# Count matrices kept in DRAM in two chunked layouts instead of one plain layout

## Chip, cores and metric

One NeuronCore of a Trainium2 chip runs the whole program. The metric is the device time of one execution in microseconds, lower is better.

## What is computed

Four graph networks are applied one after the other to x (1250 nodes, 768 features), each as x = x + network(relu(layernorm(x))): two attention convolutions, two GCN layers, two wider attention layers, and at last three relational convolutions. Only the last matters here. With 20000 edges (src, dst), each of one of three types:

```python
def rgcn_conv(h, src, dst, edge_type, w_rel, w_root, bias):
    xw = jnp.einsum('nd,rde->rne', h, w_rel)
    msg = xw[edge_type, src]
    onehot = jax.nn.one_hot(edge_type, NUM_REL, dtype=h.dtype)
    count = jax.ops.segment_sum(onehot, dst, num_segments=num_nodes)
    inv = jnp.where(count > 0, 1.0 / jnp.maximum(count, 1.0), 0.0)
    msg = msg * inv[dst, edge_type][:, None]
    agg = jax.ops.segment_sum(msg, dst, num_segments=num_nodes)
    return agg + h @ w_root + bias
h = jnp.concatenate([x, node_emb[node_type]], axis=-1)
h = jax.nn.relu(rgcn_conv(h, src, dst, edge_type, w_rel1, w_root1, b1))
h = jax.nn.relu(rgcn_conv(h, src, dst, edge_type, w_rel2, w_root2, b2))
h = jax.nn.relu(rgcn_conv(h, src, dst, edge_type, w_rel3, w_root3, b3))
```

## The kernel before

**Counting.** `count_matrices` turns the edge list into three matrices of 1250 x 1250 numbers: how many edges of type r run from node s to node d. They stand in `k.counts`, uint16, as [125 partitions, 10 blocks of sources, 3 relations, 1250 destinations]. TensorE makes them in 25 tiles of 50 destinations (`TILES`, `J`); ScalarE copies each tile from PSUM and raises `acc_free`, which starts at 2. SP waits until a fifth of the tiles is copied and stores the 250 finished columns of each relation to `k.c_dram`, a DRAM tensor [relation, 125, 10, 1250] (lines 162 to 166, four times three stores). A block ends with all engines together. `finish_counts` then stores the last fifth (line 397), sends the degrees through DRAM to get them as columns (lines 399 and 401, `deg`), computes 1/degree on VectorE, and builds an attention mask on TensorE and ScalarE (lines 459 to 463). Its last wait on SP is for all count stores, so nothing after it begins earlier; then the first layer norm begins.

**The last convolution.** `convolve` with tag `p7` runs its three layers as a fixed list of steps that every engine walks through (`schedule`). A layer is done in groups of output columns (384, 256, 256; then 384, 384 twice). A group has, per relation, a step V and four or five steps A, and once some steps R (the root weights). V multiplies h by the relation's weights and leaves the product in `v_hi` and `v_lo`. A step A multiplies one chunk of the count matrix with it. The first two layers work turned (line 3245, chunks of 312, 312, 312 and 314 destinations), the third, called natural, has the nodes on the partitions (line 3243, five chunks of 250). There are 90 steps A.

The way of a chunk: ScalarE issues its load (`load_counts`, line 2995) from `c_dram` into one of the two slots of `c16`, at the beginning of the step A two chunks earlier; a slot is free when its five pairs of blocks have been turned into fp32r by ScalarE (`stage`, line 3012), into seven slots `c_st` that TensorE reads. In the last layer and its last relation `rows_io` on SP loads the rows of x (line 2895) and stores the output rows (line 2898), two buffers each; VectorE's line 3124 adds x to the result. SP also loads weights (line 2854) and scale rows (line 2865). GpSimd splits the weights in a high and a low part (lines 2951, 2953). If some count were too large for one fp32r number a branch (`rests`) would add the rest; with these inputs it is not taken.

The convolution of the second network (`p3`) reads its counts from SBUF (`k.ctot`), not from DRAM.

## Time and profile before

| | before |
|---|---|
| time, median of 3 runs | 3787.44 us (3786.38 to 3789.44) |
| the profiled execution | 3790.86 us, span 3789.1 us |
| TensorE busy | 3237.3 us, 85% |
| VectorE, ScalarE, GpSimd busy | 45%, 31%, 15% |
| SP's DMA queue (q1) | 177127 packets, 165.62 MB, 16.3% of 16 engines |
| ScalarE's DMA queue (q10) | 112950 packets, 65.63 MB, 6.3% |
| counting and finish_counts | up to 218 us |
| last convolution | from 2181 us on |

A row of a timeline says when an instruction began and how long it took, and in brackets how long its engine had been idle before it and what ended that. A row of the DMA view counts the packets of one queue in a stretch, their bytes, and the time that they took as a share of sixteen engines: five engines always busy are 31%. A row by stretch gives the busy time of an engine there and the TensorE clock that was granted, where 1.00 is 2.4 GHz.

### The profile page before, as it was taken

To read this page: it belongs to the slowest core of one execution; us is meant where nothing else is said; L and a number is where in the kernel's file an instruction comes from. 1 tells how busy PE (TensorE), PEld (TensorE's weight loads), DVE (VectorE), ACT (ScalarE), POOL (GpSimd) and SP (SyncE) were. 2 spreads that over 40 slices of the span, in tenths; PEclk is the share of its full clock that TensorE was granted. 3 is DMA by queue.
4 is the path that set the end of the run, shared out by engine and by line. 5 is a ranking of instruction groups with operands and counts; after the bars stand their busy time and mean duration, and the time that the engine had idled before them with its cause. 6 is when DMAs were issued, how large, how long until landed. Compare 5 with 4: busy or idle time off the path is not lost. (4 is left out here: it accounts for less than half of the span.)

```text
span 3789.1 us, 54302 instructions
## 1 busy us (share of the span) xinstructions
PE 3237.3 (85%) x21324; PEld 3073.0 (81%) x21324; DVE 1711.7 (45%) x3362; ACT 1161.4 (31%) x2078; POOL 550.0 (15%) x695
## 2 busy tenths in 40 slices
PE   7756786787996779993978979999999999999898
PEld 7746775685995768882975579999999999999898
DVE  6766876753323786646766712212231212311212
ACT  3352332324433322323423412222241212312222
POOL 0001000011110551112420021011121112111110
PEclk9958887797997889995989989999999999999999
DMA  2221201132112221102132132233321323122312
GB/s 81 62 38 27 51 9 22 47 97 71 37 57 79 64 37 50 47 25 81 55 78 86 48 79 66 68 88 84 92 80 51 86 54 86 53 59 68 98 55 70
DMA packets 290385, 235.39 MB, mean 62 GB/s; under 512 B 116598, under 2 KB 276284, under 8 KB 290077
## 3 DMA queue, kind: packets, MB, share of 16 engines
q1 hardware_dynamic: 177127, 165.62, 16.3%
q10 hardware_dynamic: 112950, 65.63, 6.3%
q8 instruction: 198, 3.24, 0.4%
q14 instruction: 110, 0.90, 0.1%
HBM read 197.25 MB, written 33.96 MB: 61 GB/s over the span
## 5 line engine op out<-in xcount | busy, mean ns | idle before, releaser
L3184 PE MATMUL psum<-p_w_hi,h_lo 128*125 128x384 f32 (+1 forms) x1680 | 533.8, 318 | 42.1 <-POOL p_w_lo L2953 31.9
L3185 PE MATMUL psum<-p_w_lo,h_hi 128*125 128x384 f32 (+1 forms) x1680 | 531.5, 316 | 0.0
L3187 PE MATMUL psum<-p_w_hi,h_hi 128*125 128x384 f32 (+1 forms) x1680 | 531.1, 316 | 0.0
L3245 PE MATMUL psum<-p_c_st,p_v_lo 125*128 125x312 f32 (+1 forms) x1800 | 512.1, 310 | 17.2 <-ACT p_c_st L3012 17.2
L2332 PE MATMUL psum<-v,g_e 125*125 125x193 f32 (+4 forms) x2320 | 425.1, 342 | 102.9 <-DVE g_e L2132 102.8
L3245 PE MATMUL psum<-p_c_st,p_v_hi 125*128 125x312 f32 (+1 forms) x1800 | 510.5, 309 | 0.0
L2332 PEld LDWEIGHTS psum<-v,g_e 125*125 125x125 f32 x2320 | 383.9, 201 | 135.5 <-DVE g_e L2132 58.9
L3012 ACT CAST p_c_st<-p_c 125x624 fp32r<-125x624 uint16 (+2 forms) x450 | 285.8, 679 | 397.8 <-DMA p_c<-c_dram 218.8
L3094 DVE TENSOR_TENSOR p_v_lo<-psum,p_v_hi 125x384 fp32r<-125x384 f32 (+1 forms) x210 | 109.1, 520 | 550.3 <-ACT p_v_hi L3028 550.3
L3184 PEld LDWEIGHTS psum<-p_w_hi,h_lo 128*125 128x125 f32 x1680 | 316.3, 188 | 47.6 <-POOL p_w_lo L2953 29.6
L3245 PEld LDWEIGHTS psum<-p_c_st,p_v_lo 125*128 125x128 f32 x1800 | 339.0, 191 | 19.3 <-ACT p_c_st L3012 19.2
L2951 POOL CAST p_w_hi<-p_w_raw 128x384 fp32r<-128x384 f32 (+1 forms) x212 | 99.3, 469 | 1674.3 <-PE psum L3187 591.2
L3245 PEld LDWEIGHTS psum<-p_c_st,p_v_hi 125*128 125x128 f32 x1800 | 339.7, 191 | 0.2
L3185 PEld LDWEIGHTS psum<-p_w_lo,h_hi 128*125 128x125 f32 x1680 | 316.8, 189 | 0.0
L3187 PEld LDWEIGHTS psum<-p_w_hi,h_hi 128*125 128x125 f32 x1680 | 316.5, 188 | 0.0
L3028 ACT CAST p_v_hi<-psum 125x384 fp32r<-125x384 f32 (+1 forms) x210 | 94.4, 450 | 659.6 <-PE psum L3187 403.1
L3243 PE MATMUL psum<-p_v_lo,p_c_st 125*125 125x384 f32 (+1 forms) x900 | 271.2, 323 | 23.8 <-ACT p_c_st L3012 23.8
L3243 PE MATMUL psum<-p_v_hi,p_c_st 125*125 125x384 f32 (+1 forms) x900 | 270.1, 321 | 0.0
L1737 PE MATMUL psum<-p_w_hi,p_l_lo 128*125 128x256 f32 (+2 forms) x972 | 169.2, 317 | 84.1 <-DVE p_l_lo L1547 82.9
L1737 PEld LDWEIGHTS psum<-p_w_hi,p_l_lo 128*125 128x125 f32 (+1 forms) x972 | 144.4, 199 | 98.9 <-DVE p_l_lo L1547 93.1
L3150 DVE TENSOR_TENSOR p_tmp<-psum,p_scale 128x312 f32<-128x312 f32 (+1 forms) x130 | 62.8, 483 | 320.1 <-PE psum L3245 320.1
L2953 POOL TENSOR_TENSOR p_w_lo<-p_w_raw,p_w_hi 128x384 fp32r<-128x384 f32 (+1 forms) x212 | 193.3, 912 | 17.0
(288 smaller groups left out, 5756.7 us busy)
## 6 DMA issues: line engine op xcount, KB each, us to landing
p_c<-c_dram ACTq DMA_DIRECT2D x45, 761.7 KB
p_w_raw<-in_L_gnn_w_rel_dram SPq DMA_DIRECT2D x96, 192.0 KB
p_c<-c_dram ACTq DMA_DIRECT2D x30, 610.4 KB
p_c<-c_dram ACTq DMA_DIRECT2D x15, 766.6 KB
p_w_raw<-in_L_gnn_W_dram SPq DMA_DIRECT2D x84, 128.0 KB
c_dram<-counts SPq DMA_DIRECT2D x15, 610.4 KB
p_scale<-inv_dram SPq DMA_DIRECT2D x54, 156.0 KB
t_rows<-x_dram SPq DMA_DIRECT2D x20, 375.0 KB
```

The costliest lines, as they stand in the source:

```text
L1737: ins = pe.matmul(ps[0:P, u, :w], l[0:rows, u, b], r[0:rows, j % 2, b, :w], start=(n == 0 and b == 0), stop=(n == 2 and b == kb - 1))
L2332: ins = pe.matmul(ps[0:P, bank, off:off + c1 - c0], w[:, t * P:(t + 1) * P], v[:, b, h, c + c0:c + c1], start=first, stop=(b == NT - 1), s ...
L2951: pool.tensor_copy(w_hi[:, slot, :w], raw).then_inc(whi_made, 1)
L2953: pool.tensor_tensor(w_lo[:, slot, :w], raw, w_hi[:, slot, :w].bitcast(F32), ALU.subtract).then_inc(w_made, 1)
L3012: act.copy(c_st[:, m % CS, :, :n], src).then_inc(c_made, 1)
L3028: act.copy(v_hi[:, t, :w], prod).then_inc(vhi_made, 1)
L3094: dve.tensor_tensor(v_lo[:, t, :w], prod, high, ALU.subtract).then_inc(vlo_made, 1)
L3184: pe.matmul(prod, lo[:, b, cols], w_hi[:, slot, :w], start=(b == 0), stop=False)
L3185: pe.matmul(prod, hi[:, b, cols], w_lo[:, slot, :w], start=False, stop=False)
L3187: ins = pe.matmul(prod, hi[:, b, cols], w_hi[:, slot, :w], start=False, stop=end)
L3243: return pe.matmul(ps[0:P, 2 + u % UB, :w], counts_at[:, off:off + size], v[:, b, :w], start=start, stop=stop, skip_group_check=True)
L3245: return pe.matmul(ps[:, 2 + u % UB, :n], v[:, b, off:off + size], counts_at[:, :n], start=start, stop=stop, skip_group_check=True)
```

## The change

`c_dram` is replaced by two DRAM tensors, `c_copies`. The first keeps each relation's matrix as five blocks of 250 columns (`NATURAL`), the second as four of 312, 312, 312 and 314 (`TURNED`); inside a block a partition's ten pieces stand one behind the other. `flat` names such a block as 125 rows, `chunked` as [125, 10, n]. The count stores are now 27 instead of 15: SP issues 21 of them while counting, in the order in which their columns are finished; in `finish_counts` SP issues the last three natural ones behind that of the degrees, and ScalarE the last three turned ones ahead of its masks. The load of a chunk reads 125 rows, of 6240 B (6280 B for the last) or 5000 B, into a slot of `c16` that is now one flat row per partition. `counts_of` gives the staging its pieces.

```diff
@@ -51,6 +51,12 @@
 FULL = 256
 XS = 4
 
+TURNED = [(0, 312), (312, 312), (624, 312), (936, 314)]
+NATURAL = [(c, 2 * P) for c in range(0, N, 2 * P)]
+COPIES = sorted(((at + n, (copy, c), slice(at, at + n))
+                 for copy, parts in enumerate((NATURAL, TURNED)) for c, (at, n) in enumerate(parts)),
+                key=lambda part: part[0])
+
 
 class Signals:
 
@@ -89,11 +95,25 @@
         self.type_of = sb("type_of", [128, 1], F32)
         self.low_row = sb("low_row", [128, 1], F32)
         self.low_three = sb("low_three", [128, 1], F32)
+        self.c_copies = [nc.dram_tensor(f"c_copy{copy}", (REL, P, NT * N), U16, kind="Internal").ap() for copy in range(2)]
         self.c_out = ctx.enter_context(nc.semaphore("c_out"))
         self.inv_out = ctx.enter_context(nc.semaphore("inv_out"))
         self.consts = ctx.enter_context(nc.semaphore("consts"))
         self.x_in = ctx.enter_context(nc.semaphore("x_in"))
         self.gain_in = ctx.enter_context(nc.semaphore("gain_in"))
+
+
+    def flat(self, r, part):
+
+        copy, c = part
+        at, n = (NATURAL, TURNED)[copy][c]
+        start = r * P * NT * N + P * NT * at
+        return self.c_copies[copy].rearrange("r p m -> (r p m)")[start:start + P * NT * n].rearrange("(p m) -> p m", p=P)
+
+    def chunked(self, r, part):
+
+        copy, c = part
+        return self.flat(r, part).rearrange("p (b n) -> p b n", n=(NATURAL, TURNED)[copy][c][1])
 
 
 def count_matrices(nc, k, src, dst, etype, x, x_rows, gain, gain_rows):
@@ -159,11 +179,12 @@
                     sp.dma_start(gain_rows[:, n], a.partition_broadcast(P)).then_inc(k.x_in, 16)
                 for t in range(NT):
                     sp.dma_start(x_rows[:, t], x.rearrange("(t p) f -> p t f", p=P)[:, t]).then_inc(k.x_in, 16)
-                for g in range(4):
-                    cols = slice(g * N // 5, (g + 1) * N // 5)
-                    sp.wait_ge(acc_free, 2 + TILES // 5 * (g + 1))
+                for end, copy, cols in COPIES:
+                    if end == N:
+                        continue
+                    sp.wait_ge(acc_free, 2 + (end + J - 1) // J)
                     for r in range(REL):
-                        sp.dma_start(k.c_dram[r][:, :, cols], k.counts[:, :, r, cols]).then_inc(k.c_out, 16)
+                        sp.dma_start(k.chunked(r, copy), k.counts[:, :, r, cols]).then_inc(k.c_out, 16)
 
             @block.gpsimd
             def _(pool):
@@ -393,17 +414,17 @@
         with nc.Block(no_gpsimd_drain=True) as block:
             @block.sync
             def _(sp):
-                for r in range(REL):
-                    sp.dma_start(k.c_dram[r][:, :, 4 * N // 5:], k.counts[:, :, r, 4 * N // 5:]).then_inc(k.c_out, 16)
                 sp.wait_ge(added, 1)
                 sp.dma_start(k.deg_dram, k.degrees[P:P + 1, 0]).then_inc(deg_out, 16)
+                for r in range(REL):
+                    sp.dma_start(k.chunked(r, (0, 4)), k.counts[:, :, r, 4 * N // 5:]).then_inc(k.c_out, 16)
                 sp.wait_ge(deg_out, 16)
                 sp.dma_start(deg[:], k.deg_dram[0].rearrange("r (t p) -> p r t", p=P),
                              allow_slow_non_contiguous=True).then_inc(deg_in, 16)
                 sp.wait_ge(deg_chain, 11)
                 sp.dma_start(k.inv_dram.rearrange("r (t p) -> p r t", p=P), k.inv[:],
                              allow_slow_non_contiguous=True).then_inc(k.inv_out, 16)
-                sp.wait_ge(k.c_out, 16 * REL * 5)
+                sp.wait_ge(k.c_out, 16 * REL * len(COPIES))
 
             @block.gpsimd
             def _(pool):
@@ -453,6 +474,8 @@
 
             @block.scalar
             def _(act):
+                for r in range(REL):
+                    act.dma_start(k.chunked(r, (1, 3)), k.counts[:, :, r, TURNED[3][0]:]).then_inc(k.c_out, 16)
                 for i in range(NT):
                     for h in range(2):
                         act.wait_ge(turned, 2 * i + h + 1)
@@ -2629,9 +2652,9 @@
             self.groups.append((at, w))
             at += w
         if self.natural:
-            self.chunks = [(c, min(2 * P, N - c)) for c in range(0, N, 2 * P)]
+            self.chunks = NATURAL
         else:
-            self.chunks = [(0, 312), (312, 312), (624, 312), (936, 314)]
+            self.chunks = TURNED
 
     def units(self, g, c):
 
@@ -2698,7 +2721,7 @@
         w_hi = sb("w_hi", [128, w_slots, cw], F32R)
         w_lo = sb("w_lo", [128, w_slots, cw], F32R)
         c_st = sb("c_st", [P, CS, 2, span], F32R)
-        c16 = sb("c16", [P, 2, NT, span], U16) if relations else None
+        c16 = sb("c16", [P, 2, NT * span], U16) if relations else None
         rest_all = sb("rest_all", [P, span], F32)
         rest = sb("rest", [P, span], F32R)
         scale = sb("scale", [128, 2, span], F32)
@@ -2788,6 +2811,13 @@
                     free_at[u] = (acc_made, counts["acc"])
                 acc_at[u] = last_acc[key] = counts["acc"]
 
+        def counts_of(s, b0, b1):
+
+            at, n = layers[s.layer].chunks[s.c]
+            if not relations:
+                return k.ctot[:, b0:b1, at:at + n]
+            return c16[:, s.chunk % 2, b0 * n:b1 * n].rearrange("p (b n) -> p b n", n=n)
+
         def last_of_layer(s):
             layer = layers[s.layer]
             return s.kind == "A" and s.g == len(layer.groups) - 1 and s.r == len(layer.rels) - 1
@@ -2960,7 +2990,7 @@
                         pool.wait_ge(c_in[s.chunk % 2], 16 * (s.chunk // 2 + 1))
                     for b in range(NT):
                         m = NT * s.chunk + b
-                        src = c16[:, s.chunk % 2, b, :n] if relations else k.ctot[:, b, at:at + n]
+                        src = counts_of(s, b, b + 1)[:, 0]
                         if m:
                             pool.wait_ge(rest_used, m)
                         pool.tensor_copy(rest_all[:, :n], src).then_inc(rest_all_made, 1)
@@ -2992,7 +3022,9 @@
                             act.wait_ge(c_made, PAIRS * (s.chunk - 1))
                             with act.If_ne(large, 0):
                                 act.wait_ge(unit_done, before.unit + len(layers[before.layer].units(before.g, before.c)))
-                        act.dma_start(c16[:, s.chunk % 2, :, :n], layer.counts[s.r][:, :, at:at + n]).then_inc(c_in[s.chunk % 2], 16)
+                        act.dma_start(c16[:, s.chunk % 2, :NT * n],
+                                      k.flat(layer.counts[s.r], (0 if layer.natural else 1, s.c))).then_inc(
+                                          c_in[s.chunk % 2], 16)
 
                 def stage(s, p):
 
@@ -3008,7 +3040,7 @@
                         else:
                             before = a_steps[old]
                             act.wait_ge(unit_done, before.unit + len(layers[before.layer].units(before.g, before.c)))
-                    src = c16[:, s.chunk % 2, 2 * p:2 * p + 2, :n] if relations else k.ctot[:, 2 * p:2 * p + 2, at:at + n]
+                    src = counts_of(s, 2 * p, 2 * p + 2)
                     act.copy(c_st[:, m % CS, :, :n], src).then_inc(c_made, 1)
 
                 if relations:
@@ -3366,7 +3398,6 @@
         k.inv_dram = dram("inv_dram", (REL + 1, N))
         k.deg_dram = dram("deg_dram", (1, REL, N), U16)
         ew_dram = dram("ew_dram", (REL + 1, 2 * REL, D + 128))
-        k.c_dram = dram("c_dram", (REL, P, NT, N), U16)
         k.inv = keep("inv", [P, REL + 1, NT], F32)
         k.large = keep("large", [1, 1], I32)
         constants(nc, k)
@@ -3482,7 +3513,7 @@
         with ExitStack() as s:
             spare = [nc.alloc_sbuf_tensor_at(f"spare{n}", [P, 2, 384], F32, offset=(at + 6 * N * 4 + 31) // 32 * 32)
                      for n, at in enumerate((top, top_lo))]
-            counts = [k.c_dram[r] for r in range(REL)]
+            counts = list(range(REL))
             inv_rows = [k.inv_dram[r] for r in range(REL)]
             invs = [k.inv[:, r] for r in range(REL)]
 
```

## Rows read from the trace of the kernel before

**Rows 1.** Waits from 2300 us on: engine, tile, line <- releaser: us, times, longest.

```profile
PE psum L3243 <- ACT p_c_st L3012: 23.8, 4, 12.0
...
PE psum L3245 <- ACT p_c_st L3012: 17.2, 8, 4.5
```

**Rows 2.** By stretch, L3245: stretch, length, PE busy (matmuls), granted clock, DMA share, GB/s.

```profile
2465.63:2477.11 11.48, 11.37 (x80) 1.00 0.47 123
2533.10:2565.34 32.24, 26.27 (x160) 0.89 0.41 113
2587.88:2616.53 28.65, 25.14 (x160) 0.94 0.44 119
...
2706.54:2733.66 27.12, 23.53 (x160) 1.00 0.44 122
2756.20:2787.30 31.10, 26.52 (x160) 0.89 0.45 121
```

**Rows 3.** The same view for L3243, the last layer.

```profile
3320.38:3334.41 14.03, 13.86 (x79) 1.00 0.49 134
3418.72:3455.38 36.66, 35.31 (x200) 1.00 0.40 111
3487.01:3536.59 49.58, 37.44 (x200) 0.86 0.37 117
3666.80:3703.57 36.77, 35.52 (x200) 1.00 0.35 100
3735.22:3782.59 47.37, 37.58 (x200) 0.89 0.33 106
```

**Rows 4.** DMA queues from 2341 to 2380 us: packets, MB, share of 16 engines.

```profile
q10 hardware_dynamic: 5020, 3.13, 28.3%
```

**Rows 5.** DMA queues, from 859.9 to 874.8 us and from 416.6 to 426.1 us.

```profile
q1 hardware_dynamic: 661, 1.94, 32.2%
...
q1 hardware_dynamic: 256, 1.23, 31.3%
```

**Rows 6.** DMA queues from 3511 to 3541 us.

```profile
q1 hardware_dynamic: 1695, 2.50, 22.3%
q10 hardware_dynamic: 2087, 1.04, 11.8%
```

**Rows 7.** Timeline of SP's issues: start, length, engine, line, operation, output<-input, count.

```profile
54.08 106.12 SPq L166 DMA_DIRECT2D c_dram<-counts  x12
177.56 13.71 SPq L397 DMA_DIRECT2D c_dram<-counts  x3
...
202.11 0.27 SPq L401 DMA_DIRECT2D deg<-deg_dram  x1
217.54 0.26 SPq L404 DMA_DIRECT2D inv_dram<-inv  x1
```

**Rows 8.** The same timeline for what spans 60 to 61 us.

```profile
55.05 13.09 SPq L166 DMA_DIRECT2D c_dram<-counts  x2
```

**Rows 9.** DMA queues from 55.6 to 80.4 us, one burst of three stores.

```profile
q1 hardware_dynamic: 3765, 1.88, 34.6%
```

**Rows 10.** VectorE's timeline at the end of the first group's third relation.

```profile
3542.09 0.56 DVE L3124 SCALAR_TENSOR_TENSOR spare<-p_acc,spare 125x384 f32<-125x384 f32 x1 [3.43 <-DMA spare<-x_dram]
3542.57 0.55 DVE L3094 TENSOR_TENSOR p_v_lo<-psum,p_v_hi 125x384 fp32r<-125x384 f32 x1
```

**Rows 11.** VectorE's timeline in the last relation.

```profile
3743.38 0.56 DVE L3124 SCALAR_TENSOR_TENSOR spare<-p_acc,spare 125x384 f32<-125x384 f32 x1
...
3783.70 0.56 DVE L3124 SCALAR_TENSOR_TENSOR spare<-p_acc,spare 125x384 f32<-125x384 f32 x1
```

**Rows 12.** GpSimd's timeline at the start of the last convolution.

```profile
2196.93 0.50 POOL L2951 CAST p_w_hi<-p_w_raw 128x384 fp32r<-128x384 f32 x1 [9.28 <-DMA p_w_raw<-in_L_gnn_w_rel_dram]
```

**Rows 13.** Timeline of all engines in finish_counts.

```profile
209.55 0.18 DVE L437 TENSOR_SCALAR degree<-deg 125x30 f32<-125x30 uint16 x1 [10.80 <-DMA deg<-deg_dram]
...
211.07 0.16 DVE L445 TENSOR_REDUCE widest<-degree 125x1 f32<-125x10 f32 x1
...
215.69 1.28 ACT L464 ACT_TABLE_LOAD   x1
```

## The prediction

> **What bounds the kernel now.** I read the table of waits of the last stretch first, and asked who waits for what c_dram feeds. Line 3012 (ScalarE turns the uint16 counts of c16 into fp32r) waits for the loads, but ScalarE's idle time costs nothing by itself. What counts is TensorE: it was idle 23.8 us (L3243) and 17.2 us (L3245) for line 3012 [rows 1]. So the loads can give back some 41 us of idle, plus whatever the clock loses behind each gap. The view by stretch of the "A" steps shows both. An undisturbed pair of chunks with 256 output columns is 80 matmuls in 11.48 us, thus 160 in 22.96 us. The four relations whose four chunks come in one piece take 32.24, 28.65, 27.12 and 31.10 us, in the worst two with a granted clock of 0.89 instead of 1.00 [rows 2]. The sum of the excess is 119.11 - 91.84 = 27.3 us. In the last layer 80 matmuls take 14.03 us, so five chunks should take 35.08; they take 36.66, 36.77, 49.58 and 47.37 us, an excess of 1.6, 1.7, 14.5 and 12.3 us [rows 3]. Together 57 us of 3789 depend on how fast count chunks come.
>
> Why are they slow? In a stretch with four loads queued one behind the other the ScalarE queue (q10) moved 5020 packets in 39 us, at 28.3% of sixteen engines, so 4.5 engines' worth: 35 ns a piece, 1250 x 35 / 5 = 8.8 us a load [rows 4]. A 256-column chunk is computed in 5.74 us and a last-layer chunk in 7.0 us. A 500 B piece costs 11.8% x 16 x 30 us / 2087 = 27 ns, 6.8 us a load [rows 6].
>
> The other half of the change lies in the counting stage. There SP stores the counts in four bursts of three, from 54.08 us on [rows 7]; a burst is 3750 pieces of 500 B and occupied the queue for 24.7 us, at 34.6% of the engines [rows 9]: 8.24 us a store. Bursts come every 5 tiles, about 30 us, so 5 us are spare in each, no more.
>
> **Faster loads.** The new load has 125 pieces of 6240 B (5000 B in the last layer). The nearest rows are other 125-row transfers. Two of 5000 B pieces took 9.5 us, 31.3% of the engines; four of 3072 B pieces took 14.9 us at 32.2% [rows 5]. Both are five engines' worth, at 131 GB/s. So long pieces bring more bytes per engine, not more engines. A turned chunk (780 kB) becomes 780/131 = 6.0 us instead of 8.8, a last-layer chunk (625 kB) 4.8 us instead of 6.8. In the 256-column steps the third chunk is asked for as step 0 starts and is needed at 11.5 us; with 1.5 us of start it lands at about 8. The fourth is asked for at 5.5, lands at 14 and is needed at 17.3. Both are now in time, so I take back the whole excess of [rows 2], 27.3 us (bounds 20 to 27.3: contention with weights may leave a little), and the 3.3 us of the two undisturbed relations of the last layer.
>
> **The two relations with row traffic.** Here the 14.5 and 12.3 us do not simply go. In them SP also loads x rows and stores output rows, 125 rows of 1536 B each, in the same microseconds. From 3511 to 3541 us q1 took 22.3% and q10 11.8%, together 34.1%, thus again five engines' worth, saturated, at 119 GB/s [rows 6]. The two queues share the same five engines. VectorE adds x last: its last addition of the first group runs at 3542.09, having waited 3.43 us for x, and only then does it do the next V phase's v_lo, at 3542.57 [rows 10]. TensorE is there at the same moment. So a second path of equal length lies behind the one that is shortened. Its bytes from 3507 us on: 17 row transfers of 192 kB, 3.26 MB, and the loads served in that time, now 1.6 (2087 packets of 1250 a load in 30 us; 1.0 MB), after the change 2.2 since TensorE asks earlier (1.4 MB). Now 4.26/0.119 = 36 us; afterwards 4.66/0.128 = 36 us, with 128 GB/s as the mean of long and short pieces. VectorE is free at the same time. TensorE will wait for v_lo instead of for counts, and restarts with a lowered clock as it did behind the 12 us gaps (0.86 and 0.89 in [rows 3]), which costs 2.5 us that the present V phase doesn't pay. I book -3 us (bounds -6 and +14.5). In the last relation nothing follows but the output: its end is 16 row transfers (3.07 MB) and 2.1 loads (1.3 MB) after the second addition at 3743.38, 4.4/0.128 = 34 us, so 3778 instead of 3783.70 [rows 11]: +5 us (bounds +2 and +12.3). At the start of the stage POOL waits 9.28 us for weights behind the first two chunk loads [rows 12]; shorter loads but longer pieces ahead of each weight piece, I book 0 (bounds -5 and +5). Sum for the loads: 27.3 + 3.3 - 3 + 5 = 33 us gained, bounds 14 (20 + 3.3 - 6 + 2 - 5) and 42, or 62 where the waits of 14.5 and 12.3 us go in full.
>
> The Trainium skill, "DMA: Bandwidth & Descriptors", section "Queues, rings and completion order", says that an engine drains one queue's packet of some 9 to 17 descriptors before it turns to the next. With 6240 B pieces of 231 ns (the slope of [rows 5]) an estimate by that page is a hold of 2 to 4 us for each weight piece. It is the rival called "starved" below; the rows of small pieces can't tell it from piece by piece.
>
> **More stores.** Each relation is stored in 5 natural and 4 turned parts: 27 stores instead of 15. The pieces on the SBUF side stay 500 or 624 B, so each is still 1250 pieces. A turned store costs between 8.24 us (by pieces) and 10.3 us (by bytes); I take 9.3. Work of the five engines: 15 x 8.24 + 12 x 9.3 = 235 us; it was 124. SP has 21 of them in the counting block. The first starts 1.5 us behind 54.08, at 55.6; the others become ready sooner than the queue gets to them (tiles come every 6.1 us), so the queue runs without a break to 55.6 + 12 x 8.24 + 9 x 9.3 = 238 us. An issue returns only when the queue has room: the second and third of a burst held SP from 55.05 for 13.09 us, to 68.1, and the burst ended at 80.3, thus SP is free 12 us before the queue [rows 8, 9]. The counting block ends when SP has issued its last store, at 226 us; now TensorE ends it, and the next block begins at 177.56 [rows 7]. That is 49 us in which all engines wait at the barrier. Then finish_counts: remaining on SP's queue 10 us, three natural stores 24.7, and three turned ones on ScalarE's queue 27.9. If both queues share five engines, as in [rows 6], the last byte is at 55.6 + 235 = 291 us. The degrees go out first now, but SP waits for them before it asks for deg, which so stands behind the three stores. Now it is asked for at 202.11 and used at 209.55 [rows 7, 13]; then at 291 plus 6 = 297. From there to the inv store it is 1.7 us of small VectorE steps and 1.85 us of table load, root and reciprocal (215.69 to 217.54) [rows 7, 13], as ScalarE's masks are done by then: its three issues cost it some 28 us, its 20 masks 16, so it is free at 272, 25 us under cover. End of the block 300.5 instead of 217.5: **83 us lost**. Bounds: turned stores at 8.24, 71; at 10.3, 95; ScalarE's stores fully beside SP's, 55.
>
> The Trainium skill, "DMA: Bandwidth & Descriptors", section "Issuing engines are not separate DMA queues", says that DMAs of every issuing engine end on the same engines and that a second issuer only saves issue time. By it 83 holds, against 55 by free queues; the trace agrees, with 34.1% for both queues together [rows 6].
>
> **Forecast.** 83 - 33 = 50 us slower. The profiled execution took 3790.9 us (its span 3789.1), 3.5 above the median; 3790.9 + 50 = 3841 of that kind, on the median scale 3787.4 + 50 = **3838 us**.
>
> **Rivals.**
> *Stores run as long pieces or are covered*: the DRAM side of a store is now contiguous. If the queue moved them at the 131 GB/s of [rows 5], they cost 4.8 and 6.0 us, 144 us in all; SP would be done before TensorE at 177, and the six last ones (32 us) by 211, before 217.5. Then only the loads count: 3755 us, **faster**. It decides from the point at which a store falls under some 5.5 us. Against it: the packets of today's stores are the SBUF side's 500 B. Chance 0.08.
> *ScalarE's three stores run beside SP's*: 55 lost, 3809 us. For it only that no two store queues are seen together. 0.10.
> *The wait in the two last relations does go*, since large pieces of q10 win the engines early and the rows catch up: 17.5 and 7.3 more than booked, 3838 - 25 = 3813 us. 0.09.
> *Starved*: weights and rows wait behind long count pieces, the 33 us don't come or turn to a loss: 3787.4 + 83 = 3870 us and more. Against it: weights now have a whole V phase of slack, TensorE doesn't wait for them here. 0.08.
> *The loads are not made long*, cut up again on their way: only the stores count, 3870 us. 0.04. The forecast itself has 0.61.
>
> **Numbers.** The measurement of this kernel tells about 0.2% (7.6 us) from no change. Faster 0.09: the first rival, and 0.01 for the second and third together; same 0.02 from those two with the low bounds; slower 0.89. The forecast's own bounds are 71 - 42 and 95 - 14, so 3816 to 3868. The second rival (3809) and the third (3813) lie below that, the last two from 3870 on; the range from 3806 to 3871 leaves out the first and the worse part of these two, 0.2 in all.
>
> **What would show it.** In the profile after: the block after finish_counts begins near 302 us; SP's store issues fill 54 to 226 us without gaps; q1 has 24 stores of 1250 pieces, q10 3 of them and 90 loads of 125; the stretches of [rows 2] all take about 23 us for 160 matmuls; the wait of TensorE in the last layer stands at L3184 for v_lo L3094, not at L3243. I am wrong if the counting block ends near 177 us, or if L3184 gets long waits for weights.

## The result and the profile after

| | before | after |
|---|---|---|
| time, median | 3786.91 us (3783.25 to 3789.44, 4 runs) | 3843.39 us (3842.46 to 3844.59, 4 runs) |
| ratio after / before, 95% interval | | 1.0150 (1.0132 to 1.0168) |
| the profiled execution's span | 3789.1 us | 3840.7 us |
| first norm of layer 0 starts | 218.90 us | 294.37 us |
| TensorE busy | 3237.3 us | 3218.0 us |

56.5 us slower by the medians, 51.6 us by the two profiled executions; the forecast was 50. The 5 us between them are the executions that were profiled: that of before took 3790.86 us, 4.0 above its median, that of after 3842.46 us, 0.9 below. The queues, from the page after (packets, MB, share of 16 engines). As foreseen, q10's 112950 packets have become 90 loads x 125 + 3 stores x 1250 and a few, q1 has nine stores of 1250 more:

```profile
q1 hardware_dynamic: 188422, 172.64, 16.8%
q10 hardware_dynamic: 15465, 67.98, 4.9%
```

The counting stage, timeline of SP's issues (answers to [rows 7]) and of VectorE (answers to [rows 13]):

```profile
53.45 169.67 SPq L187 DMA_DIRECT2D c_copy<-counts  x21
...
228.12 37.03 SPq L420 DMA_DIRECT2D c_copy<-counts  x3
265.19 14.95 SPq L422 DMA_DIRECT2D deg<-deg_dram  x1
293.02 0.27 SPq L425 DMA_DIRECT2D inv_dram<-inv  x1
```
```profile
224.47 2.11 DVE L445 TENSOR_TENSOR degrees<-degrees 32x3750 uint16<-32x3750 uint16 x1 [53.17 <-PEq L76]
289.95 0.18 DVE L458 TENSOR_SCALAR degree<-deg 125x30 f32<-125x30 uint16 x1 [44.33 <-DMA deg<-deg_dram]
294.37 1.02 DVE L951 BATCH_NORM_STATS2 t_st<-x_rows 125x6 f32<-125x384 f32 x2 [1.38 <-PEq L76]
```

SP issues 21 stores without a gap until 223.1 us. VectorE stands 53 us at the barrier for that, and 44 us more for deg, whose transfer is queued behind the last stores. The first norm starts 294.37 - 218.90 = 75.5 us later.

Layer 1's 256-column relations (L3277, answers to [rows 2]; same columns as there, but with VectorE, ScalarE and GpSimd in full), and the last layer's relations (L3275, answers to [rows 3]). The third row of the second fence is the V phase behind group 0, which [rows 3] do not have:

```profile
2609.46:2632.99 23.53, 23.43 (x162) 23.08 (x161) 7.20 (x15) 10.02 (x16) 3.09 (x6) 1.00 0.43 142
2655.54:2678.83 23.29, 23.29 (x163) 23.09 (x162) 7.20 (x15) 10.02 (x16) 3.10 (x6) 1.00 0.41 143
2768.83:2791.95 23.12, 23.12 (x163) 23.05 (x162) 7.20 (x15) 10.02 (x16) 3.09 (x6) 1.00 0.44 148
2814.49:2839.34 24.85, 23.30 (x163) 23.04 (x161) 15.33 (x35) 18.35 (x40) 7.14 (x9) 1.00 0.47 149
```
```profile
3470.76:3505.94 35.18, 35.18 (x202) 35.17 (x202) 6.12 (x10) 12.32 (x21) 7.04 (x9) 1.00 0.36 124
3537.57:3572.66 35.09, 35.09 (x202) 35.09 (x202) 5.07 (x9) 12.32 (x21) 5.98 (x8) 1.00 0.37 133
3572.66:3622.29 49.63, 33.38 (x182) 33.06 (x182) 11.47 (x22) 6.87 (x14) 4.99 (x8) 0.83 0.22 72
3720.70:3755.86 35.16, 35.16 (x202) 35.16 (x201) 6.12 (x10) 12.32 (x21) 4.01 (x5) 1.00 0.32 113
3787.51:3822.66 35.15, 35.15 (x202) 35.14 (x201) 7.88 (x14) 11.71 (x21) 0.00 (x0) 1.00 0.31 108
```

The same V phase in the kernel before, by the same view:

```profile
3536.59:3568.38 31.79, 31.79 (x182) 31.55 (x181) 6.57 (x12) 6.87 (x14) 4.99 (x8) 1.00 0.25 77
```

No relation waits for counts any more: layer 1 lost 119.11 - 94.79 = 24.3 us, the last layer's four relations fell from 36.66, 49.58, 36.77 and 47.37 us to 35.1 or 35.2. But group 0's 14.5 us reappear at once: its V phase grew from 31.79 to 49.63 us. The view of waits from 3537 to 3600 us says for whom (engine, tile, line <- releaser: us, times, longest), and VectorE's timeline where it stood, there and in the last relation:

```profile
DVE spare L3156 <- DMA spare<-x_dram: 37.6, 8, 12.7
...
PE psum L3216 <- DVE p_v_lo L3126: 16.3, 1, 16.3
```
```profile
3561.92 0.56 DVE L3156 SCALAR_TENSOR_TENSOR spare<-p_acc,spare 125x384 f32<-125x384 f32 x1 [12.67 <-DMA spare<-x_dram]
...
3814.10 0.56 DVE L3156 SCALAR_TENSOR_TENSOR spare<-p_acc,spare 125x384 f32<-125x384 f32 x1 [11.05 <-DMA spare<-x_dram]
...
3835.31 0.56 DVE L3156 SCALAR_TENSOR_TENSOR spare<-p_acc,spare 125x384 f32<-125x384 f32 x1 [2.45 <-DMA spare<-x_dram]
```

VectorE adds the x rows of group 0 before it makes v_lo for the next V phase, and it waits for these rows. In the last relation the same wait moves the time behind TensorE's end: that end came at 3822.66 of 3840.7 us, so the tail is 3840.7 - 3822.66 = 18.0 us, where it was 3789.1 - 3782.59 = 6.5.

At the start of the last convolution TensorE waits a little longer for weights. The views of waits, before from 2180 to 2470 us and after from 2254 to 2545 us:

```profile
PE psum L3184 <- POOL p_w_lo L2953: 21.3, 5, 9.5
PE psum L3216 <- POOL p_w_lo L2983: 24.1, 6, 12.0
```

The balance of the two spans: counting +75.5, the networks between it and the last convolution -2.1 (its first instruction on VectorE comes at 2181.4 and at 2254.8 us), from there to layer 1's first relation +3.0, layer 1 -24.3, two undisturbed relations -3.1, group 0 with its V phase -14.5 + 17.8 = +3.3, last relation with its tail -12.2 + 11.5 = -0.7. Sum +51.6 us, all of the difference.

### The profile page after: what moved, and what is told of

Read it like the earlier page. It is cut to its first block and busy times, and to the rows that moved or that the text cites. A ratio compares the mean times of both kernels' runs of the same rounds, so it can differ in the third digit from the quotient of the medians.

```text
span 3840.7 us, 54314 instructions
## 1 busy us (share of the span) xinstructions
PE 3218.0 (84%) x21324; PEld 3057.3 (80%) x21324; DVE 1709.6 (45%) x3362; ACT 1165.4 (30%) x2078; POOL 550.4 (14%) x695
## 5 line engine op out<-in xcount | busy, mean ns | idle before, releaser
L3216 PE MATMUL psum<-p_w_hi,h_lo 128*125 128x384 f32 (+1 forms) x1680 | 534.2, 318 | 63.2 <-POOL p_w_lo L2983 34.9
L3277 PE MATMUL psum<-p_c_st,p_v_lo 125*128 125x312 f32 (+1 forms) x1800 | 506.3, 307 | 1.6 <-ACT p_c_st L3044 1.5
L3277 PE MATMUL psum<-p_c_st,p_v_hi 125*128 125x312 f32 (+1 forms) x1800 | 505.1, 306 | 0.0
L3216 PEld LDWEIGHTS psum<-p_w_hi,h_lo 128*125 128x125 f32 x1680 | 316.5, 188 | 68.8 <-POOL p_w_lo L2983 31.9
L3277 PEld LDWEIGHTS psum<-p_c_st,p_v_lo 125*128 125x128 f32 x1800 | 334.9, 189 | 2.3 <-ACT p_c_st L3044 2.2
L3277 PEld LDWEIGHTS psum<-p_c_st,p_v_hi 125*128 125x128 f32 x1800 | 335.1, 189 | 0.2
L3275 PE MATMUL psum<-p_v_lo,p_c_st 125*125 125x384 f32 (+1 forms) x900 | 267.5, 319 | 0.0
L3275 PE MATMUL psum<-p_v_hi,p_c_st 125*125 125x384 f32 (+1 forms) x900 | 267.5, 318 | 0.0
```

Source lines behind the costliest of these rows:

```text
L3216: pe.matmul(prod, lo[:, b, cols], w_hi[:, slot, :w], start=(b == 0), stop=False)
L3275: return pe.matmul(ps[0:P, 2 + u % UB, :w], counts_at[:, off:off + size], v[:, b, :w], start=start, stop=stop, skip_group_check=True)
L3277: return pe.matmul(ps[:, 2 + u % UB, :n], v[:, b, off:off + size], counts_at[:, :n], start=start, stop=stop, skip_group_check=True)
```

## The experiments

The cuts of code show the lines that matter; "..." stands for what is left out, and lines around a cut are not marked.

The theory to be tested: the stores cost their transfer time on five DMA engines; the loads gain by their longer pieces; in the last layer row transfers on the same five engines take the gain back.

| kernel | median us | before, same chip | ratio (95%) |
|---|---|---|---|
| short loads, but for 314-wide chunks | 3848.76 | 3784.35 | 1.0169 (1.0152 to 1.0186) |
| turned copy alone | 3763.05 | 3784.35 | 0.9946 (0.9930 to 0.9963) |
| few row bytes in the last layer | 3809.50 | 3784.35 | 1.0070 (1.0053 to 1.0087) |
| all stores from SP | 3838.12 | 3784.35 | 1.0142 (1.0125 to 1.0159) |
| before, 128 rows | 3753.10 | 3793.42 | 0.9892 (0.9875 to 0.9908) |
| after, 128 rows | 3750.40 | 3793.42 | 0.9879 (0.9858 to 0.9900) |
| after, stores alone 128 rows | 3786.63 | 3793.42 | 0.9978 (0.9967 to 0.9988) |
| after, all loads short | 3868.27 | 3793.42 | 1.0198 (1.0181 to 1.0215) |
| before, 126 rows | 3740.39 | 3783.60 | 0.9888 (0.9870 to 0.9907) |
| after, loads of 120 + 5 rows | 3824.67 | 3783.60 | 1.0121 (1.0098 to 1.0143) |
| before, 128 rows, x rows 120 + 5 | 3710.35 | 3783.60 | 0.9806 (0.9786 to 0.9827) |

Chips differ by up to 0.26% in the kernel before, so the ratios are compared, not the medians. The stretch from the first norm to the last convolution, in which no kernel but the last of the table differs in what it does, took 1951 to 1971 us in the profiled executions; a difference of some us between two kernels can come from there.

**Short loads.**

```diff
-        c16 = sb("c16", [P, 2, NT * span], U16)
+        c16 = sb("c16", [P, 2, NT, span], U16)
-  act.dma_start(c16[:, s.chunk % 2, :NT * n], k.flat(...))
+  act.dma_start(c16[:, s.chunk % 2, :, :n], k.chunked(...))
```

> The kernel after, both copies stored as there, but each chunk's load is again cut into 1250 pieces of 452 to 628 bytes (the staging buffer has a gap behind each row block, so the destination can't be one piece). Theory: the length of the load's pieces is what shortened the aggregation relations, so their 24.3 + 3.1 us come back, less the 3.35 us that the V phase had lost and plus the 0.7 us of the tail: 3843.4 + 25 = about 3868, relations of the second layer at about 27 to 31 us again, the V phase behind group 0 at about 32 us. Rival: the relations are shorter because a chunk is contiguous in DRAM, or because the transfers fell elsewhere in time, whatever their pieces: 3843, relations at 23 us as in the kernel after.

Neither number came: 1.0169 against 1.0150 of the kernel after is some 7 us, not 25. Rows by stretch, layer 1:

```profile
2607.77:2635.97 28.20, 25.25 (x162) 24.64 (x161) 7.51 (x15) 10.00 (x16) 5.51 (x10) 0.94 0.43 124
2658.51:2683.74 25.23, 23.73 (x163) 23.12 (x161) 7.20 (x15) 10.01 (x16) 3.10 (x6) 1.00 0.44 130
2773.74:2799.04 25.30, 23.68 (x163) 23.04 (x162) 7.20 (x15) 10.00 (x16) 3.09 (x6) 1.00 0.45 131
2821.59:2848.94 27.35, 23.67 (x163) 23.07 (x161) 16.36 (x35) 18.51 (x40) 6.35 (x9) 1.00 0.45 131
```

106.1 us, about half way between 119.1 and 94.8. The packets on q10 tell why:

```profile
q10 hardware_dynamic: 99840, 67.98, 6.1%
```

The chunk of 314 columns fills its slot of 314, so both sides are contiguous and its load is still 125 pieces. One load in four of the two turned layers stayed long, 15 in all. In the last layer (chunks of 256 or less) all were short, and everything was as before: relation 50.4 us, V phase 31.6. So a second kernel with a gap in every slot:

```diff
+        c16 = sb("c16", [P, 2, NT, span + 2], U16)
```

> The kernel after with short pieces in all loads: as the kernel whose staging buffer has the old shape, but two elements more behind each row block, since there the 314-wide chunks (one in four) had still become one long piece. Theory: the length of pieces is all that the relations gained: layer 1's four 256-column relations back from 94.8 to about 119 us (they were 106.1 with the 314-wide chunk long), last layer +1: 3843 + 25 = about 3868. Rival (half of the gain is from elsewhere, as the contiguous source): 106 us again, 3850 to 3855.

```profile
2610.58:2641.46 30.88, 24.92 (x163) 24.39 (x162) 7.33 (x15) 10.00 (x16) 5.32 (x10) 0.94 0.41 114
2663.96:2692.37 28.41, 25.16 (x163) 24.64 (x161) 7.20 (x15) 10.01 (x16) 5.20 (x10) 0.94 0.45 119
2782.32:2810.90 28.58, 25.20 (x163) 24.57 (x161) 7.20 (x15) 10.00 (x16) 5.19 (x9) 0.94 0.45 122
2833.41:2862.50 29.09, 25.10 (x163) 24.59 (x161) 16.55 (x35) 18.31 (x40) 7.20 (x10) 0.94 0.46 125
```

```profile
q10 hardware_dynamic: 116715, 67.98, 6.4%
```

The packets rose by 16875, which is 15 x 1125: now all loads are cut up. The relations take 117.0 us, all four stretches at 0.94 of the clock again, and 1.0198: 0.48% or 18 us above the kernel after where 25 were expected. The pieces are the gain in layer 1 (22 of its 24.3 us come back), with the very same contiguous DRAM copies.

**The stores.**

```diff
-                 for copy, parts in enumerate((NATURAL, TURNED)) for c, ...
+                 for copy, parts in ((1, TURNED),) for c, ...
-                for r in range(REL):
-                    sp.dma_start(k.chunked(r, (0, 4)), ...)
```

> The kernel after with the 12 stores of the turned copy alone; the 15 of the natural copy are left out, and the last layer's loads read bytes of the turned copy in the same lengths (its aggregation works on wrong counts; nothing else changes). Theory: the first norm waits for bytes leaving on five of the 16 DMA engines, so dropping half of them gives back the whole 75.5 us: 3843.4 - 75.5 = about 3768, some 19 below the kernel before, the first norm back at about 219 us of the span. Rival A: the second layout's price is its waits and its number of issues, not its bytes: 12 stores against 15 then leave a smaller part, 3790 to 3810. Rival B: the stall was hidden work moved, and what comes after grows: 3800 or more.

The cut leaves out that `flat` now reads the turned copy for both, so the last layer works with wrong counts. As the theory has it: 0.9946, and by SP's timeline the last store of the loop was issued at 157.1 us, before the counting ended. The inverses leave at 217.77 us, where it was 217.54 in [rows 7]:

```profile
66.11 90.97 SPq L187 DMA_DIRECT2D c_copy<-counts  x9
...
217.77 0.26 SPq L423 DMA_DIRECT2D inv_dram<-inv  x1
```

So the second copy costs the 75 us. This kernel leaves out its issues and its waits as well as its transfers; the kernel with 128-row stores below, which keeps all 27 of them, tells these apart.

```diff
             def _(act):
-                for r in range(REL):
-                    act.dma_start(k.chunked(r, (1, 3)), ...)
             def _(sp):
+                for r in range(REL):
+                    sp.dma_start(k.chunked(r, (1, 3)), ...)
```

> The kernel after with ScalarE's three turned stores of the last quarter issued by SP instead, behind its natural ones. Theory: both queues feed the same five DMA engines (31 to 35% busy in either), so a second queue gains nothing but the gaps: within 0 to +8 of 3843, the stores' end within 8 us of 283 us of the span. Rival: the two queues run beside each other, each with engines of its own, so the three stores (27 us of transfer) come on top: about 3870.

SP's timeline, and VectorE's first norm:

```profile
227.99 17.88 SPq L420 DMA_DIRECT2D c_copy<-counts  x3
245.90 24.89 SPq L422 DMA_DIRECT2D c_copy<-counts  x3
270.83 8.83 SPq L424 DMA_DIRECT2D deg<-deg_dram  x1
```
```profile
294.52 1.02 DVE L951 BATCH_NORM_STATS2 t_st<-x_rows 125x6 f32<-125x384 f32 x2 [1.38 <-PEq L76]
```

The same microsecond as with two queues (294.37). A second queue adds nothing to the stores.

**The rows of the last layer.** This kernel moves only a part of x and of the output in the last layer: `v = w if layer.fin == "add_x" else 32`, so 32 of 384 columns there.

```diff
-  sp.dma_start(xin[:, f % 2, :w], xs[:, t, at:at + w])
+  u = w if f < 2 else v
+  sp.dma_start(xin[:, f % 2, :u], xs[:, t, at:at + u])
-  sp.dma_start(outs[:, t - 1, at:at + w], fin[:, (f - 1) % 2, :w])
+  sp.dma_start(outs[:, t - 1, at:at + v], fin[:, (f - 1) % 2, :v])
```

> The kernel after, but the last layer's x loads (all but the first two) and all its row stores carry 32 of 384 columns (that layer's sum takes stale x columns and its output is stored in part). Theory: in the V phase behind group 0 VectorE waits for the row buffers, whose transfers share SP's queue with nothing small, so the phase falls from 49.6 to about 32 us, and the tail behind the last relation (18.0 us) loses its 11.05 us wait: 3843.4 - 18 - 9 = about 3816; the relation ahead of that phase stays at 35.2 us. Rival: the V phase is longer because TensorE waits for weights or for ScalarE's long loads that now fill the DMA engines there: 3835 to 3843, V phase at 45 us or more.

```profile
3567.18:3598.80 31.62, 31.62 (x182) 31.62 (x182) 7.76 (x14) 6.88 (x14) 5.01 (x8) 1.00 0.10 28
```

The V phase has no stall, the relation ahead of it stays at 35.09 us, and the tail is 3803.9 - 3799.17 = 4.7 us (3799.17 is the end of the last relation by stretch). The phase gives 49.6 - 31.6 = 18.0 us and the tail 18.0 - 4.7 = 13.3, together 31 us by the profile; by the ratios it is 0.8% or 30 us. The long loads are still there, and in the last layer they delay nobody else. With short loads the rows' time lies behind the relation's own wait, with long ones in front of the next phase.

**Rows of 128.** All transfers of counts and rows have 125 rows, and five engines' worth is all they ever get [rows 4, 5, 6, 9]. So I changed the number of rows alone, in the kernel before (three unused rows more in counts, c_dram and c16):

```diff
-                            end = LOW + 3 if b == LB - 1 else (b + 1) * P
+                            end = b * P + 128
-  k.c_dram = dram("c_dram", (REL, P, NT, N), U16)
+  k.c_dram = dram("c_dram", (REL, 128, NT, N), U16)
-  c16 = sb("c16", [P, 2, NT, span], U16)
+  c16 = sb("c16", [128, 2, NT, span], U16)
```

> The kernel before with 128 rows in place of 125 in the counts, their DRAM copy and the load's buffer (three rows of nothing behind the 125 that are used), one copy in its old layout, pieces still 452 to 628 bytes. Theory: a transfer of 125 rows is served by five of the 16 DMA engines and that, not the piece length, makes a load take 8.2 to 12.5 us; with 128 rows all 16 serve it as in the 128-row transfers of this trace, a load takes under 6 us, layer 1's 256-column relations fall to 23 us (119.1 to about 93, -26), and behind group 0 and at the tail the row transfers have their five engines for themselves (-10 to -16 and -6 to -12), the two inner relations -3: -45 to -57, so 3729 to 3741 where the kernel before takes 3786. Rival: short pieces are what a load pays for, so rows matter little: 3775 to 3790. Rival: the first 3 rows more cost the counting matmuls something: over 3790.

DMA queue in the 3.8 us of one load (2539.8 to 2543.6 us), that of one burst of three stores (55.7 to 68.2 us), and then by stretch a 256-column relation, group 0's relation and its V phase:

```profile
q10 hardware_dynamic: 1293, 0.80, 77.9%
...
q1 hardware_dynamic: 3886, 1.92, 106.6%
```
```profile
2538.00:2561.05 23.05, 23.05 (x163) 23.05 (x162) 7.20 (x15) 10.21 (x16) 3.09 (x6) 1.00 0.66 177
3463.53:3498.61 35.08, 35.08 (x201) 35.08 (x201) 7.88 (x14) 12.19 (x21) 5.95 (x8) 1.00 0.59 163
3498.61:3539.43 40.82, 33.54 (x181) 33.22 (x181) 8.66 (x16) 6.86 (x14) 4.99 (x8) 0.92 0.20 64
```

Pieces as short as before, but a load in 3.8 us, and every wait for counts is gone. 1.08% or 41 us faster, where 45 to 57 were expected. The V phase keeps 9 us of stall, behind row transfers that still have 125 rows, and the tail is 9.6 us. In the profiled executions the last convolution itself is 48.9 us shorter (1558.8 against 1607.7 us), as expected; 8.1 us are lost in the networks ahead of it, whose work is the same, and 1.1 us in the counting.

The same on the kernel after, for both its copies and their 27 stores (`flat` too counts 128 rows):

```diff
-  (REL, P, NT * N), U16, kind="Internal")
+  (REL, 128, NT * N), U16, kind="Internal")
-  c16 = sb("c16", [P, 2, NT * span], U16)
+  c16 = sb("c16", [128, 2, NT * span], U16)
```

> The kernel after (two copies, long pieces) with 128 rows in place of 125 in the counts, both copies and the load's buffer. Theory: the 27 stores take about a third of the time, end before VectorE needs the counts' space, and the whole 75.5 us of the counting go; long pieces add nothing to what 16 engines give a load: within 6 us of the kernel before with 128 rows, 3729 to 3747. Rival: the stores' price is their 33,750 pieces and not the engines: it stays near 3843 less 20 to 40, 3800 to 3825.

0.9879, not to be told from 0.9892: with sixteen engines two copies and long pieces bring nothing that these runs can show. Of the 75.5 us of the counting 12 stay, where none were expected: by the profiles the first norm is at 231.02 us, 11 us later than with one copy (219.97 us), and the last convolution 3.8 us shorter (1555.0 against 1558.8 us). Then with the stores alone so:

```diff
-  k.flat(layer.counts[s.r], (0 if layer.natural else 1, s.c))
+  k.flat(layer.counts[s.r], (0 if layer.natural else 1, s.c))[0:P]
```

> The kernel after with 128-row stores, but loads of 125 rows in long pieces as in it. Theory: the counting's 75.5 us go, the loads gain what they gain in the kernel after: 3843.4 - 75.5 = about 3768 (as where the natural copy is left out), the V phase behind group 0 still at about 50 us. Rival (pieces, not engines): 3800 or more.

0.9978 against 1.0150: 65 us of the 75.5 are gone by the ratios, 67.5 by the first norm, the V phase is 49.6 us as foreseen, and the first norm is at 226.90 us, 8 us later than before, which I had not expected; 0.995 had been. So, with all 27 stores, their pieces and their waits in place, the stores' price was engines, but for these 8 us.

Then the number itself, one row more than 125, in the kernel before:

```diff
-  k.c_dram = dram("c_dram", (REL, P, NT, N), U16)
+  k.c_dram = dram("c_dram", (REL, 126, NT, N), U16)
-  c16 = sb("c16", [P, 2, NT, span], U16)
+  c16 = sb("c16", [126, 2, NT, span], U16)
```

> As the kernel before with 128 rows (one copy, short pieces; 0.989 of the kernel before), but with 126 rows. Theory: how many of the 16 DMA engines serve a transfer is a divisor of its slowest count; the Trainium skill (DMA: Bandwidth & Descriptors, section Why a DMA increments its semaphore by 16 and not by 1) says the largest one up to 16, which would be 5 for 125 and 14 for 126: the time is then within 0.3% of that with 128 rows, 0.986 to 0.992 of the kernel before, and no load takes over 6 us. Rival: only a full set of 128 rows is spread wide, and one row more than 125 changes nothing: 0.998 to 1.002 of the kernel before, loads at 8 to 12 us.

0.9888, the same as with 128 rows. Group 0's relation and V phase:

```profile
3455.69:3490.77 35.08, 35.08 (x201) 35.08 (x201) 7.88 (x14) 11.99 (x21) 5.98 (x8) 1.00 0.56 162
3490.77:3533.60 42.83, 34.13 (x182) 33.81 (x182) 8.66 (x16) 6.87 (x14) 4.99 (x8) 0.88 0.19 61
```

The DMA share over the relation rose from 0.37 [rows 3] to 0.56 with a single row more, so a full set of 128 rows, the rival, is not what it takes. How many engines serve a load can be read where one runs by itself: q10 in the kernel before (2345 to 2347.7 us), with 126 rows (2341 to 2342.4 us), and with 128 rows, where q1 runs beside it (2541.1 to 2542.5 us):

```profile
q10 hardware_dynamic: 458, 0.29, 35.3%
...
q10 hardware_dynamic: 692, 0.43, 98.9%
...
q10 hardware_dynamic: 645, 0.40, 92.3%
q1 hardware_dynamic: 110, 0.10, 19.9%
```

The shares are as 5 to 14.0 to 15.9 (35.3, 98.9, 112.2%). A share over 100% says that the times of packets overlap, so only their ratios count. The next kernel needs no unused row at all:

```diff
+  for rr in (slice(0, 120), slice(120, 125)):
-      act.dma_start(c16[:, s.chunk % 2, :NT * n], k.flat(...))
+      act.dma_start(c16[rr, s.chunk % 2, :NT * n], k.flat(...)[rr])
```

> The kernel after with each chunk's load cut in two transfers, rows 0 to 119 and rows 120 to 124; no padding, stores as in it. Theory: 120 rows are served by more engines than 125, the row transfers behind group 0 find theirs free, so the V phase there falls from 49.6 to about 41 us (as with 128 rows), layer 1 loses its last 2.8 us of waits: 0.995 to 0.998 of the kernel after, thus 1.010 to 1.013 of the kernel before. Rival: 120 rows are no better than 125 and each load pays a second issue: 1.015 to 1.020 of the kernel before.

```profile
3556.07:3600.05 43.98, 34.43 (x182) 34.11 (x181) 9.74 (x18) 6.87 (x14) 4.98 (x8) 0.88 0.19 61
```

1.0121, as expected, but the interval overlaps the kernel after's (from 1.0132), so it rests on the profile. There the last convolution is 19.0 us shorter than in the kernel after: 5.7 in this V phase (44.0 us, where 41 were expected), 6.3 in the tail (11.7 us), and TensorE waits 19.4 us for `w_lo` at the start instead of 24.1 and nowhere for counts. The last kernel does to the x rows and the row stores what this one does to the loads, on top of the kernel before with 128 rows; in both kernels the semaphore counts that are waited for are doubled:

```diff
+  for rr in (slice(0, 120), slice(120, 125)):
-      sp.dma_start(xin[:, f % 2, :w], xs[:, t, at:at + w])
+      sp.dma_start(xin[rr, f % 2, :w], xs[rr, t, at:at + w])
+  for rr in (slice(0, 120), slice(120, 125)):
-      sp.dma_start(outs[:, t - 1, at:at + w], fin[:, (f - 1) % 2, :w])
+      sp.dma_start(outs[rr, t - 1, at:at + w], fin[rr, (f - 1) % 2, :w])
```

> A try to go below both: the kernel before with 128 rows of counts, and in the convolutions each x load and each row store as two transfers of 120 and 5 rows. Theory: the 9.2 us that the V phase behind group 0 still stalls (40.8 us) is a chain of row transfers of 1.6 to 1.8 us on five engines; on 15 they take about 1 us each, so the phase falls to 32 to 36 us and the tail gains 1 to 3: 3753 less 6 to 12, 0.986 to 0.988 of the kernel before. Rival: the chain is the fixed cost of each transfer, and there are now twice as many: 0.989 or above, the V phase at 41 us or more.

```profile
3474.81:3506.43 31.62, 31.62 (x182) 31.62 (x182) 6.67 (x12) 6.87 (x14) 5.00 (x8) 1.00 0.14 40
```

0.9806, 73 us faster than before and by the ratios 33 us faster than with 128 rows alone (0.9892): more than the 6 to 12 expected. The V phase gives 9.2 us, the tail (3712.3 - 3706.79 = 5.5 us) 4.1. The rest I had overlooked: the convolution of layer 0 uses the same code, and there too TensorE waited for v_lo behind row transfers. The waits of 950 to 1250 us with 128 rows alone had

```profile
PE psum L1106 <- ACT t_rows L1067: 31.5, 9, 18.4
PE psum L3184 <- DVE p_v_lo L3096: 11.1, 2, 6.4
```

and with the rows split the second of them is gone and the first is

```profile
PE psum L1106 <- ACT t_rows L1067: 28.3, 9, 14.9
```

That is 11.1 + 3.2 = 14 us of idle. By stretch the convolution of layer 0 fell from 134.6 to 126.4 us at a clock of 1.00 instead of 0.97, and what follows it, with the same 1002 matmuls, from 189.6 to 180.3 us. With the 13.3 us of the last convolution that would be 31 of the 33 us; but the second of these stretches holds only 3.2 us that are traced to rows, and the kernel with loads of 120 + 5 rows, whose row transfers are whole, came within 4 us of this one from the first norm to the last convolution (1951.0 against 1947.2 us), though TensorE there still waits 8.1 us for `v_lo`. So 21 us are placed, the rest is open.

## Why the prediction was right where it was, and where it was off

**Stores: right in kind, 7.5 us too dear.** Forecast 83, measured 75.5. Each step is in the profile: SP without a gap to 53.45 + 169.67 = 223 us (forecast 226), deg behind the stores, ScalarE's masks and three issues under cover. Two queues share the same engines, as the kernel with one queue shows, so the rival that loses 55 us falls. The mis-sized term is the work of the five engines: deg was used at 289.95 us, forecast 297. If the natural stores cost the 8.24 us booked for them, the 7.5 us put the twelve turned ones at 9.3 - 7.5/12 = 8.7 us each, nearer to the bound by pieces (8.24) than to that by bytes (10.3). Three turned stores by themselves, in the kernel with the turned copy alone, took some 27 us (67.4 to 94.3 us), 9.0 each; so a part of the 7.5 us is not placed.

**Layer 1: 24.3 us of 27.3.** I took the whole excess back; 3.0 us stayed, 1.5 of them in one wait of TensorE for line 3044, which is not there with loads of 120 + 5 rows. My bounds, 20 to 27.3, held. The two undisturbed relations gave 3.1 of 3.3.

**Start of the stage: booked 0 within 5, measured 3.0 us worse.** TensorE's longest wait for `w_lo` grew from 9.5 to 12.0 us. That is the mechanism of the rival "starved", weights behind long count pieces, at the one place where weights have no slack; from 2300 us on TensorE waits for no weights.

**Group 0: right.** Booked +3, measured +3.3: TensorE waits at L3216 for v_lo as written, and runs that phase at a clock of 0.83. That the rows and not the weights are behind it is shown by the kernel with few row bytes.

**The last relation: the step that failed.** Forecast 5 us gained, measured 0.7. That is below its own bound of 2. I had taken the rest of the stage as 4.4 MB at 128 GB/s. From the second addition (3795.68) to the last (3835.31) it took 39.6 us, not 34. The DMA view of just this stretch:

```profile
DMA packets 2368, 4.40 MB, mean 111 GB/s; under 512 B 90, under 2 KB 2115, under 8 KB 2365
```

So the bytes were as booked and the rate was the mis-sized term: 122 GB/s up to 3814.1 us, while counts were loaded too, and 101 GB/s in the 21 us behind, where only rows move and the rate dips to 50 to 70 GB/s between bursts of 125. VectorE's timeline shows a chain there: the last four additions, when no load of counts is left, come 3.1 to 4.9 us apart, each behind a wait of 2 to 3.8 us for x, since a load, an addition and a store go round through two buffers. That this round sets the pace is an argument from the timeline; the queue's share stays at 30.8% there, and no run changed the number of buffers.

**The sum was partly luck.** The counting came out 7.5 us cheaper than booked and the networks between 2.1 us shorter without a cause in the change; this relation came out 4.3, layer 1 3.0 and the start of the stage 3.0 us worse. So the sum was hit to 1.6 us of span with errors that cancel.

**Two readings in the working.** The first stretch of [rows 5] holds five transfers of 3072 B pieces, not four (1.94 MB at 0.384 each); the rate drawn from it stays. The 42 us given as the upper bound of the loads are no sum of the bounds that are named (without the two long waits they add up to 27.3 + 3.3 - 3 + 5 + 5 = 38); they enter only the lower end, 3816 us, of the forecast's own bounds.

**What the prediction did not see.** It read "five engines' worth" several times and took it as given. That was the bound of both halves of the change.

## What to carry over

When a DMA view shows the same small share for short and for long pieces, look at the number of rows first: here one more row was worth 42 us (0.9888) and a cut of the row transfers in 120 + 5 some 30 more, pieces ten times as long 18 us (1.0150 against 1.0198). A second layout of data pays its stores at the place where the producer's buffer must be drained; compare that place's spare time (5 us a burst here) with what the readers wait for. Where a wait at a relation goes, look at what else lands at that moment on the same engines: 27 us in two relations turned into 29 us next door.

## What was unexpected of the hardware

The Trainium skill, "DMA: Bandwidth & Descriptors", section "Why a DMA increments its semaphore by 16 and not by 1", says that a transfer goes to as many engines as the largest number up to 16 that divides its slowest dimension on both sides, thus five for 125, 14 for 126 and 16 for 128. The trace agrees: the shares of a load with 125, 126 and 128 rows are as 5 to 14.0 to 15.9.

Loads and stores profit unequally. A piece of a load costs 35 ns of engine time with five engines (28.3% x 16 x 39 us / 5020, [rows 4]) and 37 ns with sixteen (77.9% x 16 x 3.8 / 1293). A piece of a store costs 36 ns with five (34.6% x 16 x 24.8 / 3765, [rows 9]) and 55 ns with sixteen (106.6% x 16 x 12.5 / 3886). So 3.2 times the engines make a burst of stores only twice as fast, which fits the 8 us left to the kernel with 128-row stores. These times of pieces contain overlaps (106.6% of sixteen engines); the length of the burst, 12.5 against 24.8 us, does not. What limits the stores then was not looked into.

A transfer is cut by what is contiguous on both sides at once: a chunk that just fills its slot (314 columns) is one long piece where its neighbour of 312 is ten.
